# Cross attention: sums in four blocks in every batch, one query item per batch

## The edit

The table of sums loses its form for even batches: all batches now make four tiles after step 4, four after step 8, two after step 10 and three after step 12. All batches take the order of maximum items that the odd ones had. The first query item of a pair moves from step 1 of the even batch to step 3 of the odd batch before it (in the very first batch it stays at step 1), and the second from step 5 to step 3 of the even batch. Counters of the ring follow.

```diff
@@ -1296,8 +1296,7 @@
     RING, SCORE, SUM = 4, 0, 7
     HELD = 6
     FIRST_PROJ, FIRST_TURN = (2, 3, 5, 6), 11
-    SUMS_AFTER = ({2: (0, 1), 4: (2, 3), 6: (4, 5), 8: (6, 7), 10: (8, 9), 12: (10, 11, 12)},
-                  {4: (0, 1, 2, 3), 8: (4, 5, 6, 7), 10: (8, 9), 12: (10, 11, 12)})
+    SUMS_AFTER = {4: (0, 1, 2, 3), 8: (4, 5, 6, 7), 10: (8, 9), 12: (10, 11, 12)}
     with ExitStack() as ctx:
         sem = lambda n: ctx.enter_context(nc.semaphore("c_" + n))
         context, first = w["context"], w["first"]
@@ -1334,29 +1333,35 @@
         rest = [("rest", q) for q in range(2)]
         rows = [("rows",)]
 
-        def schedule(i, last):
+        def schedule(i, g):
+
+            last = g == PASSES - 1
 
             ahead1, ahead2 = not (last and i == HB - 1), not (last and i >= HB - 2)
             before, behind = [[] for _ in range(TJ)], [[] for _ in range(TJ)]
             if ahead1:
                 at = iter(score)
-                for j in (0, 1, 2, 4, 5, 6, 8, 9, 10) if i % 2 else (0, 2, 4, 6, 8, 9, 10):
+                for j in (0, 1, 2, 4, 5, 6, 8, 9, 10):
                     before[j].append(next(at))
-                    if j in ((4, 8, 10) if i % 2 else (2, 4, 6, 8, 10)):
+                    if j in (4, 8, 10):
                         behind[j].append(next(at))
                 before[3] += rest[:1]
                 before[7] += rest[1:]
                 before[12] += rows
+            if i % 2 == 1 and not last:
+                before[3].append(both[0])
+            if i % 2 == 0 and ahead2:
+                if g == 0 and i == 0:
+                    before[1].append(both[0])
+                before[3].append(both[1])
             if ahead2:
-                if i % 2 == 0:
-                    before[1].append(both[0])
-                    before[5].append(both[1])
                 before[12] += turn
             return list(zip(before, behind))
 
-        ITEMS = sum(slots(item) for i in range(HB) for step in schedule(i, False) for item in step[0] + step[1])
+        PASSES = B // HB
+        ITEMS = sum(slots(item) for i in range(HB) for step in schedule(i, 1) for item in step[0] + step[1])
         QUERIES = HB
-        PASSES = B // HB
+        opened = lambda g: 1 if g else 0
 
         class Ring:
 
@@ -1505,12 +1510,12 @@
                     take(ring, item, x + n, slot_of(i + n))
 
                 def one_pass(g, last):
-                    ring = Ring(g * ITEMS)
-                    ring.queries = g * QUERIES
+                    ring = Ring(g * ITEMS + opened(g))
+                    ring.queries = g * QUERIES + opened(g)
                     for i in range(HB):
                         x = g * HB + i
                         ahead2 = not (last and i >= HB - 2)
-                        for j, (early, late) in enumerate(schedule(i, last)):
+                        for j, (early, late) in enumerate(schedule(i, g)):
                             for item in early:
                                 handle(ring, item, x, i)
                             if j == 3 and x:
@@ -1602,7 +1607,7 @@
                                 if item[0] == "turn":
                                     turned_out(n, ring.base, item[1], slot_of(i + 2))
                                 if item[0] == "both":
-                                    high_both(n, ring.base, item[1], g * (HB // 2) + i // 2)
+                                    high_both(n, ring.base, item[1], g * (HB // 2) + (i + 1) // 2)
                         if last and i == HB - 1:
                             first.take_turn(act)
                         sums_out(x)
@@ -1648,6 +1653,8 @@
 
                 def put_ahead(ring, item, x, i):
                     n = 2 if item[0] in ("turn", "both") else 1
+                    if item[0] == "both" and i % 2 == 1:
+                        n = 3
                     put(ring, item, x + n, slot_of(i + n))
 
                 def scores(x, i, j):
@@ -1699,7 +1706,7 @@
                                     first.proj(pe, FIRST_PROJ.index(j))
                                 elif j == FIRST_TURN:
                                     first.turn(pe)
-                            for k in SUMS_AFTER[i % 2].get(j, ()):
+                            for k in SUMS_AFTER.get(j, ()):
                                 tile_sum(x, i, k)
                             for item in late:
                                 put_ahead(ring, item, x, i)
```

## The program it belongs to

```python
xn = _ln(x, lnx_g, lnx_b)          # x: 32 x 64 x 128
yn = _ln(y, lny_g, lny_b)          # y: 32 x 1601 x 64
q = jnp.einsum('bsc,hcd->bhsd', xn, wq)
k = jnp.einsum('btc,hcd->bhtd', yn, wk)
v = jnp.einsum('btc,hcd->bhtd', yn, wv)
a = jax.nn.softmax(jnp.einsum('bhsd,bhtd->bhst', q, k) * D ** (-0.5), axis=-1)
o = jnp.einsum('bhst,bhtd->bhsd', a, v)
```

## The kernel as it stood

| | before |
|---|---|
| median of the runs | 1547.47 us |
| the profiled execution | 1547.98 us, span 1546.2 us |
| TensorE matmul busy | 1405.1 us, 91% |
| VectorE busy | 1043.6 us, 67% |
| ScalarE busy | 730.4 us, 47% |
| L1680, sums | 392.4 us busy, 1664 matmuls |
| L1663, scores of steps 0 to 11 | 393.1 us busy, 3072 matmuls |
| L1251, one half of a `long` maximum on VectorE | 683 ns each |

### One profiled run, no edit

The page is one execution under the profiler, slowest core; times in us unless marked ns, Lnnn a source line. Parts: engine busy times, 40 slices in busy tenths (PEclk is TensorE's granted clock), DMA queues, the critical chain, the costliest instruction groups (busy, mean ns, idle before and its releaser), DMA issues. The chain is left out here.

```text
span 1546.2 us, 26204 instructions
## 1 busy us (share of the span) xinstructions
PE 1405.1 (91%) x10361; PEld 675.9 (44%) x10361; DVE 1043.6 (67%) x2062; ACT 730.4 (47%) x872; POOL 579.2 (37%) x465
## 2 busy tenths in 40 slices
PE   3788985799999999999999999999999987989888
PEld 3455653233333333333333333333333444566556
DVE  8559898676866576576576566666666337769673
ACT  1446552354555554555555555555554322343424
POOL 5124346243654345334334434434533022413220
PEclk9989997799999999999999999999999998999999
DMA  7000000301121121121021021021120000000000
GB/s 133 1 1 1 0 22 1 99 19 46 29 53 46 30 53 46 30 53 46 21 59 49 19 57 50 21 57 41 31 57 22 8 15 7 1 8 8 7 1 14
DMA packets 75781, 48.84 MB, mean 32 GB/s; under 512 B 39432, under 2 KB 66704, under 8 KB 75664
## 3 DMA queue, kind: packets, MB, share of 16 engines
q1 hardware_dynamic: 73776, 47.23, 12.5%
q10 hardware_dynamic: 1888, 0.01, 0.1%
HBM read 30.04 MB, written 1.18 MB: 20 GB/s over the span
## 5 line engine op out<-in xcount | busy, mean ns | idle before, releaser
L1595 ACT ACTIVATE cross_expd<-banks 128x1024 f32<-128x1024 f32 x384 | 390.2, 1023 | 409.5 <-PE banks L1663 407.8
L1680 PE MATMUL banks<-cross_expd,keys 128*64 128x512 f32 (+1 forms) x1664 | 392.4, 601 | 4.8 <-PE banks L1205 0.9
L1663 PE MATMUL banks<-ahead_q,ahead_ctx_T 64*128 64x512 f16 x3072 | 393.1, 378 | 3.5 <-DMA ahead_q<-ahead_max_rows 3.3
L1251 DVE TENSOR_REDUCE ahead_part_max<-banks 128x1 f32<-128x512 f32 x256 | 174.9, 683 | 196.3 <-PE banks L1198 195.1
L1663 PEld LDWEIGHTS banks<-ahead_q,ahead_ctx_T 64*128 64x128 f16 x3072 | 147.4, 94 | 150.0 <-DMA ahead_q<-ahead_max_rows 29.2
L1680 PEld LDWEIGHTS banks<-cross_expd,keys 128*64 128x64 f32 (+1 forms) x1664 | 109.6, 136 | 190.6 <-issue 168.0
L982 POOL TENSOR_TENSOR keys<-keys,context_mean 128x832 f32<-128x832 f32 x32 | 50.6, 1582 | 342.3 <-DVE context_mean L1018 272.9
L1252 DVE TENSOR_REDUCE ahead_part_max<-banks 128x1 f32<-128x512 f32 x256 | 174.3, 681 | 0.0
L1198 PE MATMUL banks<-ahead_ctx_T,ahead_q 64*128 64x512 f16 (+1 forms) x1024 | 151.4, 332 | 10.3 <-DVE ahead_part_max L1252 3.9
L989 POOL TENSOR_TENSOR context_rstd<-context_var,minus_half 128x13 f32<-128x13 f32 x32 | 77.7, 2427 | 166.5 <-DVE context_var L1024 166.3
L1255 DVE TENSOR_REDUCE ahead_part_max<-banks 128x2 f32<-128x512 f32 x128 | 88.1, 689 | 60.3 <-PE banks L1198 57.0
(11 more groups left out here) (261 smaller groups left out, 1938.8 us busy)
## 6 DMA issues: line engine op xcount, KB each, us to landing
ahead_q<-keys SPq DMA_DIRECT2D x120, 128.0 KB, 2.4
keys<-in_ctx SPq DMA_DIRECT2D x32, 384.0 KB
keys<-inverse_rows SPq DMA_DIRECT2D x64, 128.0 KB, 2.9
prep_x<-in_x SPq DMA_DIRECT2D x4, 256.0 KB, 4.5
li_a<-in_L_xattn_a_li_w SPq DMA_DIRECT2D x4, 256.0 KB, 4.4
ahead_q<-ahead_max_rows SPq DMA_DIRECT2D x64, 2.0 KB
attended<-in_L_ffn_expert_w SPq DMA_DIRECT2D x1, 1024.0 KB, 7.0
inverse_den<-attended SPq DMA_DIRECT2D x64, 2.0 KB, 2.0
```

The costliest lines, as they stand in the source:

```text
L1251: reduce(part_max[:, k, 0:1], bank, AX.X, ALU.max).then_inc(done, 1)
L1595: act.activation(expd[:, e:e + 2, 512 * (j % 2):512 * (j % 2) + 512], two, ACT.Exp, scale=SCORE_SCALE / QUERY_SCALE).then_inc(exp_done, 1)
L1663: last = nc.tensor.matmul(ps[:, SCORE + 2 * k + r, :], ctx_T[rows, slot_of(i), at:at + P], q[rows, slot_of(i), 512 * half:512 * half + 512 ...
L1680: last = nc.tensor.matmul(ps[CY * half:CY * half + CY, SUM, :], ctx_n[0:m, slot_of(i), j, :], expd[0:m, k, 512 * half:512 * half + 512], s ...
```

## A guess before measuring

The prediction took cross attention to be bound by TensorE, busy 910.13 of 925.60 us. Sixteen even batches, each 0.49 us shorter, save 7.8 us: 1547.5 - 7.8 = 1539.7 us, between 1536 and 1545 us.

## Timing with the edit

Run time went up by 0.68%.

The kernel became slower. Its median is 1556.69 us against 1546.05 us before, a ratio of 1.0068 with a 95% interval of 1.005 to 1.0087.

What follows compares the result with a forecast made beforehand.

Steps and rivals of the forecast that it cites:

- the price of the blocks: Cross attention, even batches: six blocks of sums in place of four cost TensorE 0.49 us a batch, 7.8 us over sixteen.
- Moving a query item costs TensorE nothing: Cross attention, query items moved to step 3: no cost to TensorE, as the item stands alone among scores before and after.
- the sum: Whole kernel: sixteen even batches at 0.49 us make 7.8 us, all on the path, so 1547.5 - 7.8 = 1539.7 us.
- the rival's weight: Step 3: query item behind remainder and means on three banks lets VectorE hold TensorE up, 1560 us; slower had chance 0.06.
- one more operation on VectorE: Step 3, in the slower ending: VectorE holds TensorE up for 0.68 us in each of about 30 batches, 20.4 us lost.
- VectorE's idle third: Cross attention: VectorE is idle for a third of the stage, a reason to hold the slower ending unlikely.
- the 3.65 us of sums at step 4: Sums following at step 4 give VectorE 3.65 us to catch up, a reason to hold the slower ending unlikely.

## Review

### Why the prediction was wrong

**The main cause.** The changed kernel takes 1556.69 us because TensorE waits, in most batches, for VectorE's reduction of a remainder (a `rest` item): 24 such waits, 11.8 us, stand in its trace between 320 and 1245 us, and none of this kind before. Moving one piece of VectorE's work, the means of a context, behind that reduction, with every matmul where it was, brought the time to 1540.19 us, 16.5 us less. Issuing that context's load earlier, with VectorE's order kept, brought it to 1543.63 us, 13.1 us less. So the reduction was late because of the means and, most of all, the load that they wait for.

**Right: the price of the blocks.** The prediction took six blocks of sums to cost 0.49 us more a batch than four, 7.8 us over sixteen batches. With the wait removed, going from four to six blocks in all batches made the stage 27.6 us longer. The trace names 12.5 us of that as a wait of another kind, and 0.49 us a batch remain; a single batch, less its wait, became 0.51 us longer. The float32 sums' busy time also fell by 7 us in the changed kernel.

**Wrong: "Moving a query item costs TensorE nothing, as it stands alone among scores before and after."** This is the step that failed, and the sum left its term out. On TensorE the item costs little more than before: with the means moved, so without the wait, a batch lasts 29.25 us, where 29.14 us was forecast from an odd batch and one query item before, so 0.11 us. But it also takes a bank of the ring of three. The next item, the long one of step 4, needs two banks, and with the query item in the third it needs the remainder's bank. Before, TensorE ran ahead there: its long item started 1.29 us before the remainder's reduction, and the next item came only behind 3.65 us of sums. Now the long item must wait for that reduction, and a usual batch lasts 29.68 us.

**The sum.** From the first to the last copy of the sums, 31 batch steps, the forecast was 925.6 us less 7.6 us, so 918.0 us. Measured were 937.3 us, 19.3 us more. With the means moved the stretch is 919.9 us; 17.4 us of the miss are therefore what that move takes away, the wait, which the sum had put at nothing. The 1.9 us that stay were not traced to one cause.

**Wrong: the rival's weight.** The prediction named a slower ending, in which remainder, means and ring of three make VectorE hold TensorE up, and put it at 1560 us; it gave slower a chance of 0.06. Its path was the right one: remainder, means and ring of three. Its size was near, 0.56 us a batch (17.4 / 31) in place of 0.68 us, but by chance, as 0.68 us was the price of one more operation on VectorE, and the wait came from elsewhere. Two reasons set this ending aside. VectorE's idle third is an average of the stage, and says nothing of the stretch between steps 2 and 4, where VectorE had just waited for a load. And the 3.65 us of sums at step 4 come after the long item that waits, so that they could not help it. What held TensorE up was not that one operation, as the query subtraction comes behind the remainder. It was an old delay that the ring and those sums had hidden.

### What to carry to other kernels

An item put into a ring of buffers costs not only its own matmuls: count, for the item after it, which earlier item must now be drained, and look in the trace at when the other engine drains that one. An engine's idle share (here a third of VectorE's time) is no slack at a given step; what counts is the order of its work there and what each piece waits for, a DMA load included. If work that nobody needs soon stands ahead of work that another engine waits for, move it behind: here moving the means of a context was worth 16.5 us.

### What was not expected of the hardware

A load can decide TensorE's pace from two engines away. In the kernel before, VectorE waited for the load of a context in 14 batches between 420 and 1240 us, 7.3 us in all, and TensorE did not notice; after the change the same load, waited for in 25 batches and 12.7 us in all, set the start of the long item. These are the rows of the two traces, before and after:

```profile
DVE context_total L1016 <- DMA keys<-in_ctx: 7.3, 14, 1.3
DVE context_total L1016 <- DMA keys<-in_ctx: 12.7, 25, 1.8
```

Putting the query items back did not give the kernel before, or the saving either (1547.27 us): a query item right behind an item of two banks lost 0.37 us on TensorE, of which the trace names 0.20 us as a wait. The rest is how the brackets count: from the end of the row before, where an item that does not wait starts about 0.16 us ahead of that end (0.23 us behind the start of a long item of 0.39 us). So such a bracket names less than is lost, and 24 of them, 11.8 us, together less than the 17.4 us that the stage lost.
